# Another order of dt's rows in DRAM: four writes, and landings that read one piece

## The diff under test

The rows of `dt` in DRAM change their order. Tile row p holds channel group m = p % 4 of group q = p // 4, where the 32 values of q run over 4 groups j of 8 heads. Before, DRAM row = tile row, so a landing of channels m and m + 1 (m is 0 or 2) reads, for each of 8 heads, 4 KB, with 8 KB from one head to the next. After, the DRAM row is 64 (m // 2) + 2 q + m % 2, so that the 8 pieces of 4 KB follow one another. The write becomes four transfers, one for each m, of 32 rows of 2 KB, written to every second row.

```diff
@@ softplus (ScalarE)
-            act.wait_ge(S("dt_saved"), 16 * r)
+            act.wait_ge(S("dt_saved"), 64 * r)
@@ save_dt and land_dt (SyncE)
     def save_dt(r):
 
         sp.wait_ge(S("dt"), r + 1)
-        sp.dma_start(t.dt_rows[r], t.dt).then_inc(S("dt_saved"), 16)
+        for m in range(4):
+            at = 64 * (m // 2) + m % 2
+            sp.dma_start(t.dt_rows[r][at:at + 63:2, :], t.dt[m::4, :]).then_inc(S("dt_saved"), 16)
 
     def land_dt(r, i):
 
         n = SP * r + 2 * i
         j, m = divmod(2 * i, 4)
         if i == 0:
-            sp.wait_ge(S("dt_saved"), 16 * (r + 1))
+            sp.wait_ge(S("dt_saved"), 64 * (r + 1))
         if n >= LANDINGS:
             sp.wait_ge(S("decay"), n - LANDINGS + 2)
-        heads = t.dt_rows[r][32 * j:32 * j + 32, :].rearrange("(h m) c -> h (m c)", m=4)[:, m * WIDE:(m + 2) * WIDE]
+        at = 32 * m + 16 * j
+        heads = t.dt_rows[r][at:at + 16, :].rearrange("(h m) c -> h (m c)", m=2)
         sp.dma_start(wide(t.landing, n, 2), heads.unsqueeze(0).to_broadcast([SN, HEADS, 2 * WIDE]))\
           .then_inc(S(f"dt_in{n % LANDINGS}"), 16)
```

## What the kernel has to compute

```
def _mh_ssm(x, in_w, in_b, xp_w, xp_b, dt_b, A_log, D_skip, out_w, out_b):
    ...
    dt = jax.nn.softplus(proj[..., :DI_] + dt_b)
    ...
    A = -jnp.exp(A_log).reshape(H_, P_, N_)
    ...
    def step(h, t):
        xt, dtt, Bt, Ct = t
        dA = jnp.exp(dtt[..., None] * A)
        h = h * dA + dtt[..., None] * Bt[:, :, None, :] * xt[..., None]
        y = jnp.einsum('bhpn,bhn->bhp', h, Ct)
        return (h, y)
```

## Baseline

| | |
|---|---|
| time, median of 3 runs | 299.22 us (298.78 to 299.26) |
| profiled execution, its own time | 302.11 us |
| its span, slowest core | 300.1 us |
| spans of the 8 cores | 291.9 to 300.1 us |
| VectorE busy | 216.4 us (72%) |
| TensorE busy | 211.2 us (70%) |
| GpSimd busy | 160.6 us (54%) |
| ScalarE busy | 146.3 us (49%) |
| DMA queue q1 | 37.06 MB, 48.0% of 16 engines |
| chain of waits: DMA landings of dt | 9% of the span |
| landings of dt | 32 of 512 KB, 8.0 us to landing (median) |
| saves of dt | 4 of 256 KB, 2.3 us to landing (median) |

### Its profile

One profiled execution on the slowest core, in us unless ns is written; L12 is line 12 of the kernel. 1 busy time (PEld: TensorE's weight loads), 2 busy tenths in 40 slices (PEclk: granted clock), 3 DMA queues, 4 the chain that ended last, 5 costly groups with the idle time before them and its releaser, 6 DMA issues.

```text
span 300.1 us, 2627 instructions; the slowest of 8 cores (291.9 to 300.1 us)
## 1 busy us (share of the span) xinstructions
PE 211.2 (70%) x800; PEld 73.1 (24%) x804; DVE 216.4 (72%) x231; ACT 146.3 (49%) x218; POOL 160.6 (54%) x100
## 2 busy tenths in 40 slices
PE   0098998895367866557954959477625489999993
PEld 0072242332023511111411233012200023333331
DVE  0737457778986587999998879979999635844442
ACT  3411675322627449795693368743830028333330
POOL 0018006003330036798649943999983736888882
PEclk9999999798576885958795889759855589999998
DMA  7999100000000598599806991389501822466600
GB/s 186 348 293 319 49 0 0 0 1 0 1 2 0 157 224 196 135 180 226 177 35 128 201 238 47 93 185 246 125 0 63 204 87 72 145 192 186 196 5 17
DMA packets 12145, 37.22 MB, mean 124 GB/s; under 512 B 1348, under 2 KB 3684, under 8 KB 11876
## 3 DMA queue, kind: packets, MB, share of 16 engines
q1 hardware_dynamic: 12132, 37.06, 48.0%
HBM read 34.11 MB, written 1.38 MB: 118 GB/s over the span
## 4 chain that ended last, share of the span: by engine, by line
PE 31%; DVE 30%; DMA 13%; issue 11%; ACT 8%; POOL 4%; SPq 1%; POOLq 0%; DVEq 0%; ACTq 0%
DMA arena<-dt_rows 9%; DVE arena L1273 6%; PE psum L904 6%; PE psum L895 5%; DVE psum L1265 5%; PE psum L599 5%; PE psum L896 4%; DMA arena<-in_xin 3%; DVE arena L458 3%; DVE arena L450 2%; DVE arena L419 2%; PE psum L547 2%; POOL arena L1201 1%; PE psum L852 1%; ACT arena L1097 1%
## 5 line engine op out<-in xcount | busy, mean ns | idle before, releaser
L1201 POOL TENSOR_TENSOR arena<-arena 128x1024 f32<-128x1024 f32 (+1 forms) x36 | 75.7, 2116 | 39.5 <-DVE arena L1273 38.1
L1273 DVE TENSOR_TENSOR_SCAN arena<-arena,psum 128x1024 f32<-128x1024 f32 (+1 forms) x36 | 73.3, 2045 | 5.2 <-ACT arena L1097 1.5
L1097 ACT ACTIVATE arena<-arena,neg_a 128x510 f32<-128x510 f32 x64 | 41.8, 709 | 28.7 <-DMA arena<-dt_rows 28.4
L1220 POOL TENSOR_TENSOR arena<-arena 128x512 f32<-128x512 f32 x32 | 40.5, 1269 | 14.8 <-ACT arena L1128 14.8
L1265 DVE TENSOR_TENSOR psum<-psum,arena 128x1024 f32<-128x1024 f32 x32 | 38.8, 1213 | 4.2 <-PE psum L829 2.9
L1128 ACT ACTIVATE arena<-psum 128x512 f32<-128x512 f32 x32 | 19.0, 598 | 39.4 <-PE psum L896 39.3
L1382 DVE TENSOR_TENSOR arena<-psum,arena 128x512 f32<-128x512 f32 x32 | 21.9, 689 | 20.4 <-POOL arena L1220 19.3
L852 PE MATMUL psum<-arena,pack 128*32 128x512 f32 x128 | 28.4, 856 | 10.9 <-POOL arena L1201 10.8
L833 PE MATMUL psum<-arena,rsel 96*128 96x512 bf16 x48 | 18.5, 474 | 17.0 <-DVE arena L1273 14.1
L895 PE MATMUL psum<-arena 128*128 128x512 f16 x64 | 25.5, 398 | 4.7 <-DVE arena L1273 4.7
L896 PE MATMUL psum<-arena 128*128 128x512 f16 x64 | 25.3, 395 | 0.0
(11 more groups left out here) (168 smaller groups left out, 325.8 us busy)
## 6 DMA issues: line engine op xcount, KB each, us to landing
arena<-dt_rows SPq DMA_DIRECT2D x32, 512.0 KB, 8.0
arena<-d_rows SPq DMA_DIRECT2D x14, 512.0 KB, 4.0
arena<-in_xin SPq DMA_DIRECT2D x8, 512.0 KB, 10.5
w_raw<-in_wmoe SPq DMA_DIRECT2D x1, 2048.0 KB, 20.4
arena<-arena SPq DMA_DIRECT2D x12, 128.0 KB, 7.1
pack<-in_params SPq DMA_DIRECT2D x1, 1178.0 KB, 15.8
dt_rows<-arena SPq DMA_DIRECT2D x4, 256.0 KB, 2.3
arena<-d_rows SPq DMA_DIRECT2D x4, 256.0 KB, 3.7
```

The lines of the kernel that those rows point to most:

```text
L1097: act.activation(by_seq(wide(t.decay, n, 1))[:, :, 1:T], by_seq(wide(t.landing, n, 1))[:, :, 1:T], ACT.Exp, scale=core.neg_a[:, at:at + 1] ...
L1201: pool.tensor_tensor(part, part, t.cm[r % 2].unsqueeze(1).to_broadcast([128, w, WIDE]), ALU.mult).then_inc(S("ch"), w)
L1220: pool.tensor_tensor(part, part, wide(t.landing, n, 1), ALU.mult).then_inc(S("act_d"), 1)
L1273: dve.tensor_tensor_scan(wide(t.state, n, w), wide(t.decay, n, w), wide(t.dx_bank, n, w), 0.0, ALU.mult, ALU.add)\
```

## Expected

VectorE, nearly always busy (9.70 of 10 us), was taken as the bound. The terms 0.6 - 0.5 - 1.0 - 0.3 gave -1.2 us, of which later waits should eat about 0.4: 298.4 us, range 296.4 to 300.3.

## Timing with the edit

New time over old: 1.010, so slower.

| | before | after |
|---|---|---|
| time, median of 9 executions | 299.22 us (297.86 to 299.84) | 302.42 us (300.39 to 306.12) |
| ratio of the times | | 1.010, 95% interval 1.0073 to 1.0127 |
| profiled execution, its own time | 302.11 us | 302.36 us |
| its span, mean of the 8 cores | 295.1 us | 296.0 us |
| from run 0's save to the end of the last scan, mean of the cores | 137.1 us | 138.2 us |

The kernel became slower by 1.0%. The profiled execution of the kernel before was itself 3 us above its median, because one core (core 2) was late, so the two slowest spans, 300.1 and 300.2 us, must not be set side by side. I compare means over the cores, and core 1, which took 295.2 us before and 299.7 us after.

A forecast was written before the change was run, and what follows sets the result against it.

The forecast's parts named there:

- Before runs 1 to 3 the queue waits for GpSimd's parts anyway: Queue before the landings of runs 1 to 3: this wait hides the later start; only before run 0 nothing hides it.
- Four issues of 0.33 us, about 1 us more: Queue at the save of dt: one issue becomes four, about 1 us more before landings may start; +0.6 us put down.
- Reads in one piece are some 10% quicker, 1 us per landing: Landings of dt on the chain, 9.40, 9.23 and 9.51 us: 1 us quicker each, with packets still 4 KB.
- one alone: A landing not sharing the DMA engines: said to take far less than those on the chain, minimum 2.1 us.
- Of that VectorE can take 1.8 us: VectorE's gain from quicker landings: 0.5 us in run 1, 1.0 us in run 2, 0.3 us in run 0.
- The way to the other side: Packets cost the same; only the four saves remain, with half-empty transfers and later receipts: 299.9 us; chance of slower 0.28.

The follow-up runs named there:

- run 2: Not a follow-up kernel: the third of four runs (0 to 3) inside each kernel, each with its own save of dt; changed against before, the mean core lost 0.7 us.

## Afterwards

### Why the prediction was wrong

**The main cause: the landings of dt start later, in all four runs, and quicker reads make up for only part of it.** Four saves in place of one move the first landing's issue from 2.1 to 3.8 us after the save. With four saves alone, the old order and reads kept, the kernel took 308.3 us against 299.75 us on one chip (ratio 1.026) and 305.1 us against 299.3 us on another (1.020). With the new reads alone it took what it took before (299.64 us). A delay without the split costs time too: one whole save and small idle transfers behind it, all awaited, took 302.5 us (1.010, 1.0060 to 1.0141) with the landings 3.4 us after the save, and 309.05 us (1.031) with one more such transfer, which made it 3.9 us in three runs and about 5 us in one. So a late start alone makes losses of this size; whether the split adds a little besides is open, as the one kernel meant for the same delay was later in one run.

**"Before runs 1 to 3 the queue waits for GpSimd's parts anyway": the step that failed.** What was right is the issue: the third landing of these runs was issued 8.8 us after the save, before and after. Left out was that the first two landings, issued about 1.6 us later, are then still in the DMA engines, which are full in this stretch (DMA share 1.00 to 1.06). The third and fourth share them longer and land later: on core 1 in run 2 the fourth took 8.8 us after, 7.9 us before. ScalarE takes its decays in order, the root that VectorE needs for the next normalization comes behind them, and VectorE's wait for it from 97 to 220 us grew from 0.3 to 1.8 us on this core, and from 0.8 to 1.4 us in the mean of the cores. Four saves in runs 1 to 3 alone, with the old reads, made the kernel 1.7% slower (304.6 us); I had put nothing down for them. In the changed kernel the quicker reads cover these runs for the mean core (0.9 us won in run 1, 0.7 and 0.2 us lost in runs 2 and 3), but not for every core: core 1 lost 2.2 us in run 2 alone, and the time is that of the slowest core.

**"Four issues of 0.33 us, about 1 us more": too small.** An issue of every fourth partition takes 0.51 to 0.58 us, and the start came 1.7 us later. For run 0 I put down 0.6 us; four saves in run 0 alone cost 0.7% (302.65 us), about 2 us, and the first scan began 1.6 us later. In the changed kernel, with its quicker first landing, it began 0.8 us later, and the mean core lost 1.2 us in run 0.

**"Reads in one piece are some 10% quicker, 1 us per landing": right.** With the new reads alone the same landing took 7.0 us instead of 7.9 us, in unchanged packets. One figure behind this step was misread: the least time of "one alone", 2.1 us, is that of a save; the quickest landing on the same core took 5.1 us.

**"Of that VectorE can take 1.8 us": wrong.** With the new reads alone the kernel took 299.64 us against 299.75 us, ratio 0.999 (0.9958 to 1.0023). The waits that I counted came from the profiled execution's slowest core (0.54 and 1.91 us); in the mean of its cores VectorE waited only 0.1 and 0.5 us for them. The quicker reads have a value only where the start is late: with the landings 3.4 us after the save they took 302.5 us down to 300.8 us, behind the 3.8 us of four saves 305.1 us to 303.9 us on one chip (299.4 to 296.6 us in the mean of the cores) and, not measured side by side, 308.3 us to 302.4 us. How much exactly they give back there is left open by that spread.

**The way to the other side** that I named, only the four saves remaining, had the right direction at 299.9 us and was far too small, for the same failed step.

The two traces do not add up the whole 3.2 us: the mean core lost 0.9 us of span, core 1 lost 4.5 us, of which 2.9 us lie between run 0's save and the last scan, and the one profile of before has an unusually slow core. The spans on record without a profile say more. On the chip that ran both kernels again, the mean core went from 294.3 to 296.6 us and the slowest from 297.1 to 301.5 us (means over executions): half of the loss is on every core, and the rest is that the slowest core falls further behind. Why it does is not shown.

### What to carry to other kernels

A wait at the issuing queue did not hide a late start here, because the transfer engines were not empty by then: ask not only when the next transfer is issued but what still lies ahead of it. Landings 0.9 us quicker won nothing while VectorE was busy, but landings 1.3 us later cost 1.0%; price both sides by the waits of all cores, not of the slowest one alone, and look whether the transfers stand on the chain already. Cutting one small transfer in several costs an issue each, on a queue that is waited for, and a part landed little sooner than the whole (1.9 against 2.0 to 2.4 us).

### What the runs showed of the hardware

- The time of an issue on SyncE's queue differs by the form of the transfer: a save of 128 partitions took 0.33 us to issue, one of 32 adjacent partitions 0.43 us, one of every fourth partition 0.51 to 0.58 us on the cores shown, also where it moved only 16 KB.
- A landing that reads one 32 KB piece 16 times was quicker than one that reads eight pieces of 4 KB, 8 KB apart, 16 times, with packets of the same size and number: the third landing of runs 1 to 3 took 5.5 us instead of 6.4 us in the mean of the cores.
- What makes this difference no run shows. The Trainium skill, "DMA: Bandwidth & Descriptors", section "Latency and other measured facts", has copies between HBM tensors fall from 207 GB/s at a row pitch of 512 KiB to 164 at 2 MiB and 103 at 4 MiB; no run here tried such a pitch, and the pieces that were slower to read here lay 8 KB apart.
